# The output projection writes x + attention turned; delta takes its bias on DVE, without the matrix of deviations

**Profile.** The page is one execution under the profiler, slowest core; times in us unless marked ns, Lnnn a source line. Parts: engine busy times, 40 slices in busy tenths (PEclk is TensorE's granted clock), DMA queues, the critical chain, the costliest instruction groups (busy, mean ns, idle before and its releaser), DMA issues.

```text
span 97.7 us, 1788 instructions; the slowest of 8 cores (95.8 to 97.7 us)
## 1 busy us (share of the span) xinstructions
PE 86.4 (88%) x642; PEld 72.7 (74%) x643; DVE 64.1 (66%) x151; ACT 57.5 (59%) x137; POOL 37.4 (38%) x53
## 2 busy tenths in 40 slices
PE   4967698958999979999999998989989989999990
PEld 1227697937899969999879876554759777989980
DVE  1360285599896758799877626478899931685551
ACT  5200170855678699995999803449999811746530
POOL 3000565992522799992000430099750810000000
PEclk9999999999999999999999999999999999999999
DMA  2599989999999988810000000000000000000001
GB/s 46 71 276 299 320 249 331 352 341 320 229 359 320 146 46 182 296 54 7 0 0 0 0 0 0 0 0 0 0 7 0 3 0 0 0 7 0 0 0 54
DMA packets 4168, 10.54 MB, mean 108 GB/s; under 512 B 576, under 2 KB 1472, under 8 KB 3648
## 3 DMA queue, kind: packets, MB, share of 16 engines
q1 hardware_dynamic: 4160, 10.43, 38.4%
HBM read 10.30 MB, written 0.13 MB: 107 GB/s over the span
## 4 chain that ended last, share of the span: by engine, by line
PE 57%; DVE 22%; DMA 7%; issue 5%; ACT 4%; POOLq 1%; POOL 1%; SPq 0%; DVEq 0%; ACTq 0%
PE ps L410 20%; PE ps L703 7%; DMA wq<-in_wq 7%; DVE probs L1004 4%; DVE qk_lo L988 4%; PE ps L612 4%; PE ps L537 4%; PE ps L402 3%; DVE terms L1112 3%; PE ps L495 3%; PE ps L403 2%; DVE driven L1105 2%; PE ps L730 2%; PE ps L646 2%; DVE pT_lo L1011 1%
## 5 line engine op out<-in xcount | busy, mean ns | idle before, releaser
L764 ACT ACTIVATE probs<-ps,neg_max 128x257 f32<-128x257 f32 x16 | 7.7, 481 | 7.1 <-DVE neg_max L995 7.1
L1021 DVE SCALAR_TENSOR_TENSOR zT<-last_probs,rows,ps 128x256 f32<-128x256 f32 x16 | 7.0, 476 | 3.6 <-PE ps L410 3.6
L755 ACT CAST qk_hi<-ps 128x512 fp32r<-128x512 f32 x8 | 4.1, 604 | 7.2 <-PE ps L452 7.2
L703 PE MATMUL ps<-h,w 128*128 128x256 f32 x64 | 8.2, 284 | 0.1
L703 PEld LDWEIGHTS ps<-h,w 128*128 128x128 f32 x64 | 7.8, 188 | 0.5 <-DVE h L1152 0.3
L630 PE MATMUL ps<-driven,tri_b 128*128 128x256 f32 x32 | 7.5, 381 | 0.5 <-DVE driven L1105 0.5
L410 PE MATMUL ps<-pT_hi,ctx_hi 128*128 128x256 f32 x32 | 6.7, 291 | 1.1 <-issue 1.0
L1004 DVE TENSOR_SCALAR probs<-probs,inv_sum 128x257 f32<-128x257 f32 x16 | 7.4, 508 | 0.3
L410 PE MATMUL ps<-ctxT_hi,qk_hi 128*128 128x258 f32 x32 | 7.2, 306 | 0.3 <-DVE qk_lo L988 0.3
L630 PEld LDWEIGHTS ps<-driven,tri_b 128*128 128x128 f32 x32 | 5.9, 190 | 2.0 <-issue 1.3
L417 PE MATMUL ps<-idle 128*128 128x512 bf16 x18 | 6.1, 474 | 1.2 <-DVE idle L938 1.2
(11 more groups left out here) (166 smaller groups left out, 230.0 us busy)
## 6 DMA issues: line engine op xcount, KB each, us to landing
ctxT_raw<-in_ctxT SPq DMA_DIRECT2D x4, 258.0 KB, 10.2
wq<-in_wq SPq DMA_DIRECT2D x2, 512.0 KB, 7.8
wkT<-in_wk SPq DMA_DIRECT2D x2, 512.0 KB, 9.5
ctx_raw<-in_ctx SPq DMA_DIRECT2D x4, 256.0 KB, 11.0
wv<-in_wv SPq DMA_DIRECT2D x1, 1024.0 KB, 14.5
wo<-in_wo SPq DMA_DIRECT2D x1, 1024.0 KB, 17.4
k<-in_k SPq DMA_DIRECT2D x1, 1024.0 KB, 17.6
a_rows<-in_a_rows SPq DMA_DIRECT2D x1, 1024.0 KB, 10.6
```

What stands on the lines that cost most here:

```text
L703: return pe.matmul(bank(H2_BANK[i], 2 * P, j * 2 * P), w1[:, c, f:f + P], parts(h1, c), start=first, stop=(c == FC - 1), skip_group_check= ...
L764: last = act.activation(probs[u % PB][:, gi, 0:SK], bank(2 * (u % 2) + gi, SK), ACT.Exp, bias=neg_max[:, u % PB, gi:gi + 1], accum_out=row ...
L1021: last = dve.scalar_tensor_tensor(zT[:, c, half * H // 2:(half + 1) * H // 2, b * L:(b + 1) * L], last_probs[u % 2][:].rearrange("p (h q) ...
```

**Old kernel.**

| what | value |
|---|---|
| time, median of 3 runs | 99.52 us (99.07 to 99.56) |
| the profiled execution's own time | 99.78 us |
| its span on the slowest core | 97.7 us |
| busy share of the span | PE 88%, PEld 74%, DVE 66%, ACT 59%, POOL 38% |
| the chain that ended last, by engine | PE 57%, DVE 22%, DMA 7%, issue 5%, ACT 4%, POOL 1% |
| PE's granted clock in the 40 slices | 9 (90% or more) throughout |

**Reference program.**

```python
x = x + _L0_xattn_ref(_layernorm(x), ctx, ctx, Wq, bq, ...)   # ends in z @ Wo + bo
x = x + _L0_attn_ref(_layernorm(x), W_x, W_dt, b_dt, ...)     # the scan
x = x + _L0_ffn_ref(_layernorm(x), ...)

def _L0_attn_ref(x, W_x, W_dt, b_dt, A_log, D, W_out, b_out):
    x_dbl = x @ W_x                       # 64 columns for delta, 16 for B, 16 for C
    delta = softplus(x_dbl[..., :64] @ W_dt + b_dt)
    y = selective_scan(x, delta, -exp(A_log), B, C, D)
    return y @ W_out + b_out
```

**Patch.**

`project` swaps its operands: `wo` is the stationary one and `oT` moves, so the sum comes out with channels on the partitions, in two banks of 128 columns, and `xb` is put in ahead by two matmuls with the identity. ACT copies one half to `x1T` and DVE the other. PE transposes `x1T` back to rows in PSUM; the statistics read that bank, and DVE copies it to `x1`. The matmul with `dev`, and `dev` and `std2` themselves, are gone: DVE scales the product and adds the bias in one instruction (`steps`), ACT takes exp and log of it without the cap, and `delta` is the larger of `steps` and the capped log. The skip sum into bank 7 takes two matmuls of `x1T` with the identity in place of one of `x1`.

```diff
@@ -137,7 +137,6 @@
         bdt = sb("bdt", [P, D])
         wxd_c = sb("wxd_c", [RANK, D])
         wxd_mean = sb("wxd_mean", [RANK, 1])
-        std2 = sb("std2", [P, 1])
         wout = sb("wout", [P, DC, D])
         k0 = sb("k0", [P, 2 * DC, F], U8)
         k1 = sb("k1", [P, FC, F], U8)
@@ -186,7 +185,7 @@
             [(n, [P, D], F32) for n in ("x1", "xn2", "sp", "delta")]
             + [(n, [P, DC, P], F32) for n in ("xn2T", "rT")] + [("tri_b", [P, NS, P], F32)])
         r_rows = sb("r_rows", [P, D])
-        dev, x1T = in_probs([("dev", [P, P], F32), ("x1T", [P, DC, P], F32)])
+        x1T, steps = in_probs([("x1T", [P, DC, P], F32), ("steps", [P, D], F32)])
         bc = sb("bc", [P, 2 * NS])
         *w, inv_w0, inv_w1 = in_zT([(n, [P, DC, NCH, P], F32) for n in ("decay0", "decay1", "inv0", "inv1")])
@@ -221,6 +220,7 @@
         Q_BANK = [7, 2]
         QK_BANK = [4, 5, 6, 7, 4, 5, 6, 7]
         VALUES_BANK = [0, 1, 4]
+        X1T = [2, 5]
         NUM_BANK = [4, 5, 6, 2, 3]
         H1_GROUPS = [(0, 1), (1, 1), (2, 2), (4, 2), (6, 2)]
@@ -529,12 +529,19 @@
                         last.then_inc(sig["o_summed"], 1)
             def project(half):
+                if half == 0:
+                    pe.wait_ge(sig["xb_ready"], 1)
+                    for d in range(DC):
+                        pe.matmul(bank(X1T[d], P), xb[:, d * P:(d + 1) * P], ident, start=True, stop=False,
+                                  skip_group_check=True)
                 for c in range(4 * half, 4 * half + 4):
                     if c % 4 == 0:
                         pe.wait_ge(sig["oT_ready"], half + 1)
                     if c == 6:
                         pe.wait_ge(sig["oT_ready"], half + 2)
-                    last = pe.matmul(bank(2, D), oT[:, c, :], wo[:, c, :], start=(c == 0), stop=(c == PAIRS - 1))
+                    for d in range(DC):
+                        last = pe.matmul(bank(X1T[d], P), wo[:, c, d * P:(d + 1) * P], oT[:, c, :], start=False,
+                                         stop=(c == PAIRS - 1), skip_group_check=True)
                 if half:
                     last.then_inc(sig["attn_summed"], 1)
@@ -571,17 +578,16 @@
             pe.wait_ge(sig["bout_in"], 16)
             pe.matmul(bank(7, D), ones[:], bout[0:1, :], start=True, stop=False)
             keep_awake(1, 1)
-            pe.wait_ge(sig["x1_ready"], 1)
+            pe.wait_ge(sig["x1T_act"], 1)
+            pe.wait_ge(sig["x1T_dve"], 1)
             for c in range(DC):
-                last = pe.transpose(bank(0, P, c * P), x1[:, c * P:(c + 1) * P], ident)
+                last = pe.transpose(bank(0, P, c * P), x1T[:, c, :], ident)
             last.then_inc(sig["x1_turned"], 1)
-            pe.matmul(bank(7, D), ident, x1[:], start=False, stop=False).then_inc(sig["skip_summed"], 1)
             pe.wait_ge(sig["wc_ready"], 1)
-            pe.wait_ge(sig["x1T2_ready"], 1)
-            two(bank(6, D), lambda k: x1T[:, k, :], lambda k: wc[:, k, :], stop=False)
-            pe.wait_ge(sig["bdt_in"], 16)
-            pe.wait_ge(sig["dev_ready"], 1)
-            pe.matmul(bank(6, D), dev[:], bdt[:], start=False, stop=True).then_inc(sig["dt_summed"], 1)
+            two(bank(6, D), lambda k: x1T[:, k, :], lambda k: wc[:, k, :]).then_inc(sig["dt_summed"], 1)
+            for c in range(DC):
+                last = pe.matmul(bank(7, P, c * P), x1T[:, c, :], ident, start=False, stop=False, skip_group_check=True)
+            last.then_inc(sig["skip_summed"], 1)
             pe.wait_ge(sig["xn2_ready"], 1)
             for c in range(DC):
                 last = pe.transpose(bank(0, P, c * P), xn2[:, c * P:(c + 1) * P], ident)
@@ -849,16 +855,15 @@
             act.copy(wc[:].rearrange("p c n -> p (c n)"), bank(3)).then_inc(sig["wc_ready"], 1)
             act.wait_ge(sig["a_rows_in"], 16)
             act.activation(a_rows[:], a_rows[:], ACT.Exp).then_inc(sig["a_rows_ready"], 1)
-            act.wait_ge(sig["x1_turned"], 1)
-            act.copy(x1T[:].rearrange("p c n -> p (c n)"), bank(0, D)).then_inc(sig["x1T2_ready"], 1)
+            act.wait_ge(sig["attn_summed"], 1)
+            act.copy(x1T[:, 0, :], bank(X1T[0], P)).then_inc(sig["x1T_act"], 1)
             act.wait_ge(sig["var2_ready"], 1)
             act.activation(lnv[:, 1:2], mv[:, 1, 1:2], ACT.Ln, bias=eps[:, 0:1]).then_inc(sig["ln2_ready"], 1)
             act.wait_ge(sig["ln2_ready"], 1)
-            act.activation(std2[:], lnv[:, 1:2], ACT.Exp, scale=0.5).then_inc(sig["std2_ready"], 1)
             act.activation(rstd[:, 1:2], lnv[:, 1:2], ACT.Exp, scale=-0.5).then_inc(sig["rstd2_ready"], 1)
-            act.wait_ge(sig["sp_min"], 1)
-            act.activation(sp[:], sp[:], ACT.Exp).then_inc(sig["sp_exp"], 1)
+            act.wait_ge(sig["sp_ready"], 1)
+            act.activation(sp[:], steps[:], ACT.Exp).then_inc(sig["sp_exp"], 1)
             act.wait_ge(sig["sp_exp"], 1)
             act.activation(sp[:], sp[:], ACT.Ln, bias=1.0).then_inc(sig["sp_ln"], 1)
             act.wait_ge(sig["bc_summed"], 1)
@@ -1065,21 +1070,22 @@
             values_copy(6, 2, 4)
             dve.wait_ge(sig["attn_summed"], 1)
-            dve.wait_ge(sig["xb_ready"], 1)
-            dve.tensor_tensor(x1[:], bank(2, D), xb[:], ALU.add).then_inc(sig["x1_ready"], 1)
+            dve.tensor_copy(x1T[:, 1, :], bank(X1T[1], P)).then_inc(sig["x1T_dve"], 1)
+            dve.wait_ge(sig["x1_turned"], 1)
+            statistics(1, bank(0, D))
+            dve.tensor_copy(x1[:], bank(0, D)).then_inc(sig["x1_ready"], 1)
             dve.wait_ge(sig["x1_ready"], 1)
-            statistics(1, x1[:])
-            dve.wait_ge(sig["std2_ready"], 1)
-            dve.tensor_scalar(dev[:], ident, std2[:], None, ALU.mult).then_inc(sig["dev_ready"], 1)
             dve.wait_ge(sig["rstd2_ready"], 1)
             dve.tensor_scalar(xn2[:], x1[:], mv[:, 1, 0:1], rstd[:, 1:2], ALU.subtract, ALU.mult) \
                 .then_inc(sig["xn2_ready"], 1)
+            dve.wait_ge(sig["bdt_in"], 16)
             dve.wait_ge(sig["dt_summed"], 1)
-            dve.tensor_scalar(sp[:], bank(6, D), rstd[:, 1:2], SP_CAP, ALU.mult, ALU.min).then_inc(sig["sp_min"], 1)
+            dve.scalar_tensor_tensor(steps[:], bank(6, D), rstd[:, 1:2], bdt[:], ALU.mult, ALU.add) \
+                .then_inc(sig["sp_ready"], 1)
             dve.wait_ge(sig["xn2_turned"], 1)
             dve.tensor_copy(xn2T[:].rearrange("p c n -> p (c n)"), bank(0, D)).then_inc(sig["xn2T_ready"], 1)
             dve.wait_ge(sig["sp_ln"], 1)
-            dve.scalar_tensor_tensor(delta[:], bank(6, D), rstd[:, 1:2], sp[:], ALU.mult, ALU.max) \
+            dve.scalar_tensor_tensor(delta[:], sp[:], SP_CAP, steps[:], ALU.min, ALU.max) \
                 .then_inc(sig["delta_ready"], 1)
             dve.wait_ge(sig["delta_ready"], 1)
             dve.wait_ge(sig["skip_summed"], 1)
```

More of the change, by code:

```diff
@@ L59 @@
 scores_ready max_ready exp_done inv_ready probs_ready p_turned last_turned pT_hi pT_lo last_ready z_summed zT_ready
-o_summed oT_ready attn_summed x1_ready stats2_ready var2_ready ln2_ready std2_ready rstd2_ready xn2_ready x1_turned x1T2_ready dev_ready wxd_mean wxd_c_ready xn2_laid
-xn2_turned xn2T_ready dt_summed bc_summed bc_ready sp_min sp_exp sp_ln delta_ready du_ready rows_summed rows_ready first_logs last_logs skip_summed r_summed rT_ready
+o_summed oT_ready attn_summed x1_ready stats2_ready var2_ready ln2_ready rstd2_ready xn2_ready x1_turned x1T_act x1T_dve wxd_mean wxd_c_ready xn2_laid
+xn2_turned xn2T_ready dt_summed bc_summed bc_ready sp_ready sp_exp sp_ln delta_ready du_ready rows_summed rows_ready first_logs last_logs skip_summed r_summed rT_ready
 tri_b_ready ar_summed w_ready l_ready inv_w_ready driven_ready num_summed terms_ready term_ready part_ready
```

**After the run.** The kernel now needs 0.66% less time.

The kernel after took 98.74 us against 99.38 us for the kernel before (medians of 8 executions each): a ratio of 0.9934, 95% interval 0.9914 to 0.9955. The prediction was 99.4 us.

The account below looks back on a forecast made before the run. The prediction took one serial strand, from PE's projection to DVE's scaling of the product at 62.19 us, to set the end; added and removed work left that near 62.1, about 0.1 us earlier, so 99.4 us, range 98.8 to 100.1.

Parts of the forecast that it names:

- The two matmuls that put in the residual cost 0.44 us: On PE in the projection: the two matmuls putting in `xb` are new, PE had no gap there, +0.44 us.
- Projecting with small matmuls: On PE: four matmuls of 256 columns took 1.73 us; eight of 128 at 0.22 us would take 1.76.
- The projection ends 0.44 us later: On PE: the projection would end near 58.90 us instead of 58.46.
- The weight loads might not hide: Strongest way to slower: weight loads unhidden, 0.1 us more for each of 18 small matmuls, kernel ending near 101.2 us.
- The transposes follow the projection's end as closely as before: On PE: transposes 0.6 to 0.74 us behind the projection's end, taking 0.38; statistics then start near 60.0, not 58.92.
- The strand moves from the product to the statistics: Product done near 60.9 us, `rstd` near 61.15, so the statistics set the end, about 0.1 us earlier.
- The scaling with bias ends 0.1 us earlier than the old scaling: On DVE: after `xn2` (0.41 us), the scaling with bias (0.48) ends near 62.1 us; the old one ended at 62.19.
- Whatever shifts that instant shifts the end by about as much: A shift in the end of DVE's scaling of the product, 62.19 us, moves the kernel's end by about as much.

Follow-up runs that it names:

- before_tail_moved: The kernel before with 32 unused bytes per partition put ahead of the turned probabilities, moving only them and what lies behind; 99.24 us, ratio 0.9973.
- before_pe_longer: The kernel before with its 9 warm-up matmuls of 512 columns made 29 of 160; own time less longest span 102.88 - 100.8 = 2.08 us.
- after_undone_sides: The kernel after with 32 unused bytes kept where `std2` stood and one covered DVE wait left out (187 instructions); 99.63 us, ratio 1.0035.
- before_dve_plus1: The kernel before with one useless 128x1 memset added on DVE, no other address moved; 98.78 us, ratio 0.9927.
- after_unmoved: The kernel after with 32 unused bytes per partition kept where `std2` stood, so later tensors have the addresses of before; 98.85 us, ratio 0.9948.
- after_again: The kernel after unchanged, run again beside the others on the same chip; 98.46 us, ratio 0.9878, from four executions.
- after_act_plus1: The kernel after with one unneeded 128x1 copy added on ACT near the start; own time less longest span 98.69 - 97.0 = 1.69 us.
- after_signal_plus1: The kernel after with one unused signal more, 148 instead of 147; own time less longest span 98.95 - 97.2 = 1.75 us.

**Why the prediction was wrong, and where it was right.**

The forecast was 99.4 us, between 98.8 and 100.1; the kernel after took 98.74. The main cause of the 0.64 us gain is not in the rebuilt stretch. It is two side effects of the diff.

First, DVE's program became one instruction longer (187 to 188, by a wait), and that took about 0.35 us out of the time around the span: with one useless memset added to DVE in the kernel before, and nothing else, the execution's own time exceeded the longest core's span by 1.73 us instead of 2.08, and the ratio to before was 0.9927 (0.9888 to 0.9966), where these 0.35 us alone would make 0.9965 and the rest is, as far as is known, scatter of the spans. Over every execution whose cores are on record the two ranges do not meet: 2.04 to 2.18 us in the kernels with 187 DVE instructions, 1.69 to 1.81 in those with 188, whatever the operations and the addresses.

Second, removing the 4-byte tensor `std2` moved all later tensors down by 32 bytes: the kernel before with only those addresses changed took 99.03 us, ratio 0.9957 (0.9927 to 0.9986). On that chip the mean span of a core was 96.25 us in the kernel before, 95.73 with the addresses of after alone, 96.27 with the operations of after alone and 95.76 with both (standard errors 0.04 to 0.09): the addresses took off 0.5, the operations nothing.

With both undone and all new operations kept, the kernel took 99.63 us, ratio 1.0035 (1.0002 to 1.0067). The sum by traces: -0.35 around the span, -0.19 in the attention's matmuls, 0 to -0.25 in the second layer, +0.05 in the rebuilt stretch, so -0.5 to -0.75 us for a measured -0.64.

To a gain of over 0.5% the forecast gave a chance of 0.30, but named nothing that would bring one. Point by point, with times counted from the end of the last weighted context (52.82 us in the trace before, 52.31 after):

- *The two matmuls that put in the residual cost 0.44 us.* They took 0.44. Projecting with small matmuls was called free; the two halves took 1.79 + 1.98 us against 1.73 + 1.93, so 0.11 us more.
- *The projection ends 0.44 us later.* It ended 6.16 us on instead of 5.60: 0.56 later, those two terms together.
- *The weight loads might not hide, which would cost 1.8 us.* They hid, but for that 0.11.
- *The transposes follow the projection's end as closely as before, and the statistics start near 60.0 in the clock of the trace before.* The first half held: they began 59.25 - 58.47 = 0.78 us behind it, and 59.20 - 58.42 = 0.78 before. The statistics were to start 7.18 us on; they did so at 59.67 - 52.31 = 7.36, later by 0.18, of which 0.12 is the projection.
- *The strand moves from the product to the statistics.* Right as far as `xn2`: the chain of waits after goes through statistics, aggregate, log, rstd and `xn2`, none of which stood in the chain before, and the matmul with the bias is out of it. From `xn2`, though, the chain does not go on through the scaling, as the forecast had it: it runs on in PE's queue, through the turning of `xn2`, the product for B and C and two idle matmuls. On all eight cores of both kernels `delta` ended 0.14 or 0.15 us ahead of the first matmul on it; before, that matmul waited 0.27 us for `delta`, and after, it followed an idle matmul without a wait. So both strands now end together, and by this trace a faster `delta` alone would have gained nothing.
- *The scaling with bias ends 0.1 us earlier than the old scaling.* It ended 61.32 + 0.48 - 52.31 = 9.49 us on, against 62.19 - 52.82 = 9.37: 0.12 later. `delta` took 0.43 us instead of 0.48, now with both operands in SBUF; in all +0.05 us for the first matmul on `delta`. So of the forecast -0.1 the sign was wrong and the size small.
- *Whatever shifts that instant shifts the end by about as much.* This is the step that failed. It held for the strand (from the first matmul on `delta` to `y_out` it took 31.31 us before and 31.28 after), but it took the strand for all that the diff touches. The sum had no term for where the freed bytes put every later tensor, nor for the length of an engine's program, and these two, at least 0.35 + 0.19 us, were worth over ten times the strand's change of 0.05.

What stays open is the mechanism of the first. The DMA records of the traces show one last read of instructions after the output has left: one packet of 8 KB on the queue that the page calls q14 (the page of the kernel after has 3 packets, 0.02 MB, of it within the span, and on q8 5 of 16 KB, 0.08 MB). In the kernel before, on core 6, the output's last packet ended at 96.94 us and this read began at 99.32; in the kernel after, on core 7, at 96.51 and 98.40. Over the eight cores of each trace it began behind the output's last packet by:

| run | DVE instructions; records in the trace | us |
|---|---|---|
| before | 187; 185 | 2.35 to 2.52 |
| before_tail_moved | 187; 185 | 2.33 to 2.51 |
| before_pe_longer | 187; 185 | 2.34 to 2.65 |
| after_undone_sides | 187; 185 | 2.32 to 2.72 |
| before_dve_plus1 | 188; 186 | 1.84 to 2.13 |
| after | 188; 186 | 1.88 to 2.31 |
| after_unmoved | 188; 186 | 1.86 to 2.18 |
| after_again | 188; 186 | 1.86 to 2.30 |
| after_act_plus1 | 188; 186 | 1.84 to 2.06 |
| after_signal_plus1 | 188; 186 | 1.84 to 2.16 |

So the read comes earlier in every trace with 188. Only the count of instructions was varied, and only by one: how one more instruction brings this read forward is not shown, nor in what work around the span the 0.35 us was saved.

Open too is which tensor's address counts. With only the turned probabilities and what lies behind them moved, the second piece of 24 passes came down to 2.85 to 2.87 us, the second layer, whose operands had not moved, stayed, and the ratio of 0.9973 (0.9938 to 1.0008) tells nothing. That it is the multiple of 64 which counts fits the placements that were run, but no other offsets were tried.

**What to carry to other kernels.**

Before a gain or loss of half a per cent is credited to an edit, lay the two traces on one another at the last instant ahead of the edit, and compare the execution's own time less the longest span as well: what is in neither stretch comes from elsewhere. Then take the side effects alone, as a pad that restores the addresses and an instruction that restores the program's length; both cost one line. Count the instructions in the trace afterwards: a copy added to ACT took over a wait that had been an instruction of its own, and the program stayed as long as it was (168 ACT records with the copy and without it). Where all else in a kernel is tuned, try such shifts on purpose, since here they were worth more (at least 0.35 + 0.19 us) than the redesign of a stretch (0.05 us, and that a loss).

**What was not expected of the hardware.**

- One more instruction on one engine, a 128x1 memset, shortened the execution by about 0.35 us outside every core's span (2.08 to 1.73 us), while 20 more matmuls on PE in the kernel before, or one more signal in the kernel after, changed nothing of it (2.08, and 1.75 against 1.71 to 1.80).
- Moving their operands by 32 bytes, from odd multiples of 32 to multiples of 64, took 24 matmul passes from 2.89 to 2.86 us, and 56 passes of the second layer from 6.89 to 6.63, the latter on three of eight cores in one execution and on all eight in another: at one and the same address both lengths occur (6.62 to 6.64 and 6.86 or 6.87), but at the addresses of before only the long one, 6.88 to 6.90 us on every core of six traces.
